# Halves of the first job, a match-replacement router and earlier memsets in an eight-core decoder layer

## The chip, the cores and the metric

The kernel runs on the eight cores of one Trainium2 chip. Each core works on two of the sixteen batches and needs nothing from the others. The time is that of the slowest core, in device microseconds. Before the change it is 67.56 us, the median of three runs (67.21 to 68.07).

## The reference

One decoder layer on x of 16 batches, 128 tokens and 256 features, with 16 heads of 16. In short:

```python
x = layernorm(x + attn(x))                  # own layernorm inside, causal, biases on q, k, v, out
x = layernorm(x + xattn(x, ctx, mask))      # rmsnorm, key mask, sigmoid gate on the output
x = layernorm(x + ffn(x))                   # 8 experts of 64, top 2, plus a shared one

# in ffn
logits = x @ gate_w.T
probs = softmax(logits)
rw, sel = top_k(probs, 2)
rw = rw / rw.sum(-1)
combine = zeros(T, 8).at[arange(T)[:, None], sel].add(rw)
```

All arithmetic is in f32, and softmax subtracts the row maximum. Of equal logits the top two take the one that comes first.

## The kernel before

Each core holds its two batches b = 0 and 1 with 128 tokens on the 128 partitions. The program is written out by hand: every engine has its own list of calls at the end of its block, and that list is its order. Engines wait for each other by semaphores alone. TensorE's list decides most of it, as TensorE is a queue that goes on only when the wait at its head is met.

There are four attention jobs (n, b): n = 0 is self-attention (names with _a), n = 1 cross-attention (names with _b). The sixteen heads lie in four PSUM banks of the tensor S, four heads to a bank r, and bank r is computed from row group r of 32 partitions. The other PSUM tensor is G, with GA and GB for each batch. One job runs like this:

- `maxima_a`, `maxima_b` (L644, L662): TensorE writes the mask pattern into S and adds the products of query and key in bf16 (the high half of the f32 words), all four banks in turn. VectorE's `maxima` (L379) then reduces S to row maxima nm, two banks a call; j = 0 and j = 1 are these two halves.
- `turn_maxima` (L682) transposes nm, and ScalarE's `turned_maxima` copies it to nmt.
- `scores` (L686) computes keys times queries again, in f32 and the other way round, into S; `subtract` (L699) subtracts the maxima by a product with `head_row`, by halves j.
- ScalarE's `weights` (L274) is the exponential, a half j a call, into e.
- `attend` (L711) multiplies with the values, VectorE's `attended` and `normalised` (L384, L390) transpose, divide and transpose to o_t, and `out_a` or `out_b` projects.

The first layernorm of each batch starts with `statistics_x` and `norm_x` on VectorE, with the power -1/2 on GpSimd (`rstd`, L183) between them; `turn_x` on TensorE follows. VectorE works on batch 0 as far as `normed_a` before it takes the statistics of batch 1. GpSimd also writes the patterns `later_key` and `earlier_query` and sets the ones of v_a and v_b (L203 to L205).

In the last stage `router` gives eight logits lg to each token. VectorE finds the two largest (`logits`, L435), and `router_choice` (L444) makes out of them, in six small operations, the mask `chosen` with 0.5 at the two experts, the first one of equals. ScalarE's tanh of the logits less their middle gives the weights, `router_weights` multiplies, `weighted` puts them on the inner values, `turn_inner` transposes these, and `up` projects.

A matmul that only keeps TensorE busy is `keep_clock` (L596), 512 columns of bf16; `clock_first`, `clock_out` and `clock_late` stand in the list as such fillers.

Of the kernel before, what the change touches and what calls it, by code (L numbers as in the profile page):

```python
# [31 lines left out]
OFF = 96  # L32
EXT = P + 2 * OFF
# [5 lines left out]
def decoder_layer(nc, x, ctx_in, mask_in, vecs_in, rows_in, wa_in, wo_a_in, wb_in, wdn_in, wup_in, out):  # L39
    es = ExitStack()  # L40
    with es:
# [9 lines left out]
        def sems(names):  # L51
# [5 lines left out]
        ones = sb("ones", [P, NE])  # L57
# [44 lines left out]
        lg, top8, is_above, is_second, count, taken, chosen, share = (  # L102
            each(n, [P, NE]) for n in "lg top8 is_above is_second count taken chosen share".split())
        mid, above = (each(n, [P, 1]) for n in ("mid", "above"))
# [26 lines left out]
        def job(n, j):  # L131
            return n * NJ + j + 1
# [12 lines left out]

        def query_bank(b, c):
            return bank(0)[:, 0:P] if b == 0 and c == 1 else GB[b][:, c * P:(c + 1) * P]
# [32 lines left out]
        def _(pool):  # L180
# [42 lines left out]
        def _(act):  # L223
# [46 lines left out]
            def turned_maxima(n, b):  # L270
                act.wait_ge(mt_mm[b], n + 1)
                ac.activation(nmt[b][:, :], turned(b), ACT.Copy).then_inc(mt_sb[b], 1)  # L272
# [15 lines left out]
            def router_tanh(b):  # L288
                act.wait_ge(mid_ok[b], 1)
                ac.activation(share[b][:, :], lg[b][:, :], ACT.Tanh, bias=mid[b][:, :]).then_inc(tanh_ok[b], 1)  # L290
# [18 lines left out]
            turned_maxima(0, 0)  # L309
            keys_a(1)  # L310
            weights(0, 0, 0)
            weights(0, 0, 1)
            residual_a(0)
            keys_values_b(0)
            values_a(1)
            turned_maxima(0, 1)
            residual_a(1)
            weights(0, 1, 0)
            weights(0, 1, 1)
            gate_b(0)  # L320
            turned_maxima(1, 0)
            keys_values_b(1)
            weights(1, 0, 0)
            weights(1, 0, 1)
            gate_b(1)
            turned_maxima(1, 1)
# [3 lines left out]
            turned_x2(0)  # L330
            router_tanh(0)
            shared_inner(0)
# [7 lines left out]
            inner(1, 0)  # L340
            inner(1, 1)
            residual_c(1)
# [3 lines left out]
        def _(dve):  # L346
# [88 lines left out]
            def logits(b):  # L435
                dve.wait_ge(lg_mm[b], 1)
                v.tensor_copy(lg[b][:, :], bank(2 * b)[:, BD:BD + NE]).then_inc(lg_sb[b], 1)
                dve.drain()
                v.max(top8[b][:, :], lg[b][:, :])
# [522 lines left out]
```

## Time and profile before

| | before |
|---|---|
| median of 3 runs | 67.56 us (67.21 to 68.07) |
| profiled execution | 67.63 us |
| span of the slowest core (core 1) | 65.2 us (eight cores: 64.3 to 65.2) |
| TensorE busy (PE) | 53.0 us, 81% |
| VectorE busy (DVE) | 42.3 us, 65% |
| ScalarE busy (ACT) | 22.8 us, 35% |
| GpSimd busy (POOL) | 13.5 us, 21% |
| granted TensorE clock, core 1 | 0.986 |

Times in the profile are microseconds from the start of the span; names such as L381 are lines of the kernel before. A matmul of f32 has two records in the trace, so `x16` on such a line means eight matmuls. The end of a matmul is modelled and lies somewhat behind the start of the next one, so the pace is read from start to start. A busy share is a mean over stages, and only the stage in question says what a change in it is worth.

### The profile page before, as it was taken

How to read it: one execution, taken by the hardware profiler on the slowest of the kernel's cores; microseconds unless marked ns; L12 is line 12 of the kernel's file. 1: busy time of each engine (PE TensorE's matmuls, PEld its weight loads, DVE VectorE, ACT ScalarE, POOL GpSimd, SP SyncE). 2: the span in 40 equal slices, each digit the busy share in tenths (PEclk: the TensorE clock that was granted, in tenths of full speed). 3: DMA queues.
4: the chain of work that ended last, by engine and by line, in shares of the span. 5: the costliest groups of instructions: out<-in, count | busy, mean ns of one | idle time of the engine just before them, and what ended most of it. 6: DMA issues, size and time to landing. Idle time of an engine off the chain costs nothing.

```text
span 65.2 us, 1520 instructions; the slowest of 8 cores (64.3 to 65.2 us)
## 1 busy us (share of the span) xinstructions
PE 53.0 (81%) x595; PEld 36.2 (55%) x595; DVE 42.3 (65%) x131; ACT 22.8 (35%) x47; POOL 13.5 (21%) x30
## 2 busy tenths in 40 slices
PE   3997889979989695999987997669499769989400
PEld 1332755758758473959665575444396448758200
DVE  3733596992559957569955599555887834845450
ACT  0092232075700638310079121596224403550000
POOL 5714389960000051000060000003000030002030
PEclk9999999999999999999999999999999999999995
DMA  0879799999400000000000000000000000000022
GB/s 0 138 174 267 230 348 310 317 317 311 175 0 10 0 0 0 0 0 10 0 0 0 0 0 0 10 0 0 0 0 0 0 0 0 0 0 5 0 77 84
DMA packets 2318, 4.54 MB, mean 70 GB/s; under 512 B 516, under 2 KB 1028, under 8 KB 2312
## 3 DMA queue, kind: packets, MB, share of 16 engines
q1 hardware_dynamic: 2016, 4.40, 22.3%
q10 hardware_dynamic: 296, 0.06, 0.5%
q8 instruction: 4, 0.07, 0.4%
q14 instruction: 2, 0.02, 0.1%
HBM read 4.19 MB, written 0.26 MB: 68 GB/s over the span
## 4 chain that ended last, share of the span: by engine, by line
DVE 41%; PE 28%; issue 8%; DVEq 8%; POOL 5%; DMA 5%; POOLq 1%
DVE nm L381 12%; DMA x_in<-in_x 5%; PE G L759 4%; PE S L696 3%; PE G L721 3%; PE G L590 3%; DVE o_t L395 3%; DVE tn L392 3%; DVE xn L355 3%; PE S L640 2%; DVE ut L386 2%; DVEq L387 2%; POOL rs_b L185 2%; DVEq L489 2%; POOL rs_x L185 2%
## 5 line engine op out<-in xcount | busy, mean ns | idle before, releaser
L381 DVE TENSOR_REDUCE nm<-S 128x8 bf16<-128x1024 f32 x8 | 9.3, 1208 | 1.2 <-PE S L657 0.6
L598 PE MATMUL S<-ones_bf 128*128 128x512 bf16 x17 | 6.5, 528 | 1.1 <-DVE ones_bf L498 1.1
L185 POOL TENSOR_TENSOR rs_r<-mv_r,neg_half 128x1 f32<-128x1 f32 x2 | 1.1, 548 | 17.9 <-DVE mv_a L402 17.9
L185 POOL TENSOR_TENSOR rs_b<-mv_b,neg_half 128x1 f32<-128x1 f32 x2 | 1.2, 586 | 17.4 <-DVE mv_b L352 17.4
L276 ACT ACTIVATE e<-S,key_bias 128x1024 f32<-128x1024 f32 x4 | 4.2, 1110 | 1.4 <-PE S L707 1.4
L276 ACT ACTIVATE e<-S 128x1024 f32<-128x1024 f32 x4 | 3.9, 1021 | 2.0 <-PE S L707 2.0
L211 POOL TENSOR_TENSOR rowt<-rowt 64x512 f32<-64x512 f32 (+3 forms) x4 | 4.4, 1097 | 0.6 <-DVE xn L355 0.3
L816 PE MATMUL G<-wup,h_t 128*128 128x256 f32 x16 | 4.3, 379 | 0.0
L598 PEld LDWEIGHTS S<-ones_bf 128*128 128x128 bf16 x17 | 1.9, 124 | 3.7 <-issue 2.4
L386 DVE STREAM_TRANSPOSE ut<-G 128x512 f32<-128x512 f32 x4 | 2.8, 712 | 1.8 <-PE G L721 1.8
L590 PE MATMUL S<-wdn,t 128*128 128x72 f32 (+1 forms) x16 | 3.3, 330 | 0.0
L816 PEld LDWEIGHTS G<-wup,h_t 128*128 128x128 f32 x16 | 2.9, 190 | 0.3
L759 PE MATMUL G<-t,wb 128*128 128x128 f32 x16 | 2.3, 286 | 0.9 <-DVE t L414 0.9
L272 ACT ACTIVATE nmt<-G 128x128 bf16<-128x128 bf16 x4 | 1.1, 277 | 5.4 <-PE G L684 5.4
L185 POOL TENSOR_TENSOR rs_c<-mv_c,neg_half 128x1 f32<-128x1 f32 x2 | 1.1, 548 | 8.7 <-DVE mv_c L352 8.7
L419 DVE TENSOR_TENSOR q_b<-G,parity 128x256 f32<-128x256 f32 x4 | 1.7, 424 | 1.7 <-PE G L759 1.7
L759 PEld LDWEIGHTS G<-t,wb 128*128 128x128 f32 x16 | 1.9, 191 | 1.5 <-issue 0.8
L721 PE MATMUL G<-e,v_b 128*32 128x128 f32 x64 | 2.2, 276 | 0.5 <-ACT e L276 0.5
L590 PEld LDWEIGHTS S<-wdn,t 128*128 128x128 f32 x16 | 2.4, 190 | 0.3
L590 PE MATMUL G<-wb,o_t 128*128 128x256 f32 x8 | 2.1, 388 | 0.5 <-DVE o_t L395 0.5
L355 DVE TENSOR_SCALAR xn<-x_in,mv_x,rs_x 128x256 f32<-128x256 f32 x2 | 1.6, 824 | 1.4 <-POOL rs_x L185 1.4
L584 PE MATMUL G<-c_t,wb 128*128 128x128 f32 x16 | 2.3, 286 | 0.2 <-DVE ut L386 0.2
(152 smaller groups left out, 118.5 us busy)
## 6 DMA issues: line engine op xcount, KB each, us to landing
wb<-in_wb SPq DMA_DIRECT2D x2, 512.0 KB, 7.9
wa<-in_wa SPq DMA_DIRECT2D x3, 256.0 KB, 4.9
wup<-in_wup SPq DMA_DIRECT2D x1, 640.0 KB, 11.9
wdn<-in_wdn SPq DMA_DIRECT2D x1, 584.0 KB, 10.2
x_in<-in_x SPq DMA_DIRECT2D x2, 128.0 KB, 3.7
c_t<-in_ctx SPq DMA_DIRECT2D x1, 256.0 KB, 6.1
wo_a<-in_wo_a SPq DMA_DIRECT2D x1, 256.0 KB, 7.7
wb<-in_wb SPq DMA_DIRECT2D x1, 256.0 KB, 9.2
```

Of the source, the lines that this page charges most:

```text
L185: gp.tensor_tensor(rs[b][:, :], mv[b][:, 1:2], neg_half[:, :], ALU.pow).then_inc(rs_ok[b], 1)
L211: gp.tensor_tensor(rowt[rows, cols], rowt[rows, cols], high(rowt[rows, :])[:, cols], ALU.subtract).then_inc(part_ok, 1)
L276: ac.activation(e[b][:, 2 * j:2 * j + 2, :, :, :].rearrange("p r c a q -> p (r c a q)"), S[:, 2 * j:2 * j + 2, :, :, :].rearrange("p r c a ...
L355: return v.tensor_scalar(dst[b][:, :], y, mv[b][:, 0:1], rs[b][:, :], ALU.subtract, ALU.mult)
L381: v.tensor_reduce(nm[b][:, 2 * j:2 * j + 2, 0:HP], S[:, 2 * j:2 * j + 2, :, :, :].rearrange("p r c a k -> p r (c a) k"), op=ALU.max, axis= ...
L386: v.transpose(ut[b][:, :, :, :, :].rearrange("p a n s d -> p (a n s d)"), GB[b]).then_inc(u_rd[b], 1)
L584: last = mm(dst[:, c * P:(c + 1) * P], w[:, k, c * P:(c + 1) * P], src[:, k, :], start=(k == 0), stop=(k == KC - 1))
L590: last = mm(dst, src[:, k, :], w[:, k, :], start=start and k == 0, stop=(k == KC - 1), skip_group_check=True)
L598: mm(dst.rearrange("p (n k) -> p n k", k=P), ones_bf[:, :], ones_bf[:, :].unsqueeze(1).to_broadcast([P, 4, P]), start=True, stop=True)
L721: last = mm(GB[b][32 * r:32 * r + 32, i:i + P], v_[b][:, NHC * c + 2 * r + a, :, :].rearrange("p s d -> p (s d)"), e[b][:, r, c, a, :], st ...
L759: last = mm(dst[:, 0:P], wb[:, 0, k, c * P:(c + 1) * P], t2[b][:, k, :], start=(k == 0), stop=(k == KC - 1))
L816: last = mm(GA[b][:, 0:D], h_t[b][:, (i + 2) % EC, :], wup[:, i, :], start=False, stop=(i == EC - 1), skip_group_check=True)
```

## The change

1. The four memsets of ones on GpSimd stand ahead of the second `rstd` of `mv_x` instead of behind it.
2. `maxima_a` and `maxima_b` are called once for each half j: mask pattern and products of two banks, then of the other two. Each half waits only for the exponential half that used the same banks.
3. For job (0, 0) `turn_maxima`, `turned_maxima`, `scores` and `subtract` run by halves too. The others keep whole calls.
4. The second half of the query of batch 0 is projected into bank 3 and not into bank 0, and the early clock matmuls go to bank 0.
5. The lists of TensorE, VectorE and ScalarE are in another order.
6. `router_choice` is one match replacement and one compare. lg has six more columns that hold a fill value, and the eight values looked for are the two largest and six fills.

```diff
-            rstd(1, mv_x, rs_x, mvx_ok, rsx_ok)
             for b in range(NB):
                 gp.memset(v_a[b][:, :, 1, :], 1.0)
                 gp.memset(v_b[b][:, :, 1, :], 2.0).then_inc(weight_ok[b], 1)
+            rstd(1, mv_x, rs_x, mvx_ok, rsx_ok)
...
-            return bank(0)[:, 0:P] if b == 0 and c == 1 else GB[b][:, c * P:(c + 1) * P]
+            return bank(3)[:, 0:P] if b == 0 and c == 1 else GB[b][:, c * P:(c + 1) * P]
...
-                v.tensor_scalar(is_second[b][:, :], lg[b][:, :], second, 0.5, ALU.is_equal, ALU.mult)
-                v.tensor_scalar(above[b][:, :], largest, second, 0.5, ALU.is_gt, ALU.mult)
-                v.tensor_scalar(is_above[b][:, :], lg[b][:, :], second, 0.5, ALU.is_gt, ALU.mult)
-                dve.drain()
-                v.tensor_tensor_scan(count[b][:, :], ones[:, :], is_second[b][:, :], above[b][:, :], ALU.mult, ALU.add)
-                dve.drain()
-                v.scalar_tensor_tensor(out=taken[b][:, :], in0=count[b][:, :], scalar=1.0, in1=is_second[b][:, :],
-                                       op0=ALU.is_le, op1=ALU.mult)
-                dve.drain()
-                v.tensor_tensor(chosen[b][:, :], is_above[b][:, :], taken[b][:, :], ALU.add)
-                dve.drain()
+                two_and_fill = top8[b][:, :].rearrange("p (n k) -> p n k", k=NE)[:, :, 0:2]
+                v.match_replace(left[b][:, :], two_and_fill, lg[b][:, :], MARK)
+                dve.drain()
+                v.tensor_scalar(chosen[b][:, :], left[b][:, 0:NE], MARK, 0.5, ALU.is_equal, ALU.mult)
...
+            def query_key(q, k, b, j):
+                for c in range(KC):
+                    for a in range(2):
+                        for r in (2 * j, 2 * j + 1):
+                            g = slice(32 * r, 32 * r + 32)
+                            last = mm(S[:, r, c, a, :], high(q[b][g, c, a, :]), high(k[b][g, c, :]),
+                                      start=False, stop=True, skip_group_check=True)
+                last.then_inc(max_mm[b], 1)
...
+            def maxima_a(b, j):
                 if b == 0:
                     pe.wait_ge(pattern_ok, 3)
                 else:
-                    pe.wait_ge(e_ok[0], job(0, 1))
-                causal(later_key, range(1, NR))
+                    pe.wait_ge(e_ok[0], job(0, j))
+                if b == 0 and j == 1:
+                    pe.wait_ge(qa_sb[b], 2)
+                causal(later_key, (2 * j, 2 * j + 1))
                 pe.wait_ge(ka_sb[b], 1)
                 pe.wait_ge(qa_sb[b], 2)
-                causal(later_key, (0,))
...
+            def scores(n, b, js=(0, 1)):
                 q, k = ((q_a, k_a), (q_b, k_b))[n]
-                pe.wait_ge(nm_ok[b], job(n, 1))
+                banks = range(2 * js[0], 2 * js[-1] + 2)
+                pe.wait_ge(nm_ok[b], job(n, js[-1]))
                 if n == 0:
                     if b == 0:
                         pe.wait_ge(pattern_ok, 4)
-                    causal(earlier_query)
+                    causal(earlier_query, banks)
                 for c in range(KC):
-                    for r in range(NR):
+                    for r in banks:
```

GpSimd's order before, from the select on `earlier_query` on:

```order
L200 AFFINE_SELECT earlier_query<-earlier_query 128x320
L185 TENSOR_TENSOR rs_x<-mv_x,neg_half 128x1
L204 MEMSET v_a 128x16x16
L205 MEMSET v_b 128x16x16
L204 MEMSET v_a 128x16x16
L205 MEMSET v_b 128x16x16
L211 TENSOR_TENSOR rowt<-rowt 64x512
```

And GpSimd's order in the changed kernel:

```order
L205 AFFINE_SELECT earlier_query<-earlier_query 128x320
L208 MEMSET v_a 128x16x16
L209 MEMSET v_b 128x16x16
L208 MEMSET v_a 128x16x16
L209 MEMSET v_b 128x16x16
L190 TENSOR_TENSOR rs_x<-mv_x,neg_half 128x1
L216 TENSOR_TENSOR rowt<-rowt 64x512
```

The four memsets have moved from behind the deviation of batch 1 to between the select and that deviation.

TensorE's order before, from the first maxima to the values that are attended (each row a run of like matmuls; S and G are the PSUM tensors, nm the maxima, t_0 and t_1 the normed inputs of the two batches):

```order
L640 MATMUL S<-later_key,identb 32x512 x16
L657 MATMUL S<-k_a,q_a 128x128 x16
L584 MATMUL G<-t_1,wa 128x128 x4
L594 MATMUL G<-rowt,ones_bf 128x256
L590 MATMUL G<-wa,t_0 128x256 x2
L684 MATMUL G<-identb,nm 128x128
L640 MATMUL S<-earlier_query,identb 32x512 x16
L696 MATMUL S<-q_a,k_a 128x256 x8
L707 MATMUL S<-nmt,head_row 128x128 x16
L619 MATMUL G<-t_1,wa 128x128 x4
```

The changed kernel's order of TensorE from the second half of the first maxima on:

```order
L650 MATMUL S<-k_a,q_a 128x128 x8
L585 MATMUL G<-t_1,wa 128x128 x4
L620 MATMUL G<-t_1,wa 128x128 x4
L595 MATMUL G<-rowt,ones_bf 128x256
L591 MATMUL G<-wa,t_0 128x256 x2
L681 MATMUL G<-identb,nm 64x128 x2
L641 MATMUL S<-earlier_query,identb 32x512 x8
L696 MATMUL S<-q_a,k_a 128x256 x4
L707 MATMUL S<-nmt,head_row 128x128 x8
L641 MATMUL S<-earlier_query,identb 32x512 x8
L696 MATMUL S<-q_a,k_a 128x256 x4
L707 MATMUL S<-nmt,head_row 128x128 x8
```

The query projection of batch 1 (t_1) stands ahead of the turn of the maxima instead of behind the subtraction, and pattern, scores and subtraction come twice with half the matmuls.

VectorE's order in the changed kernel from the middle of the two largest logits (mid) to the weighted inner values (hc), once for each batch:

```order
L448 SCALAR_TENSOR_TENSOR mid<-top,neg_half 128x1
L453 MATCH_REPLACE left<-top,lg 128x14
L455 TENSOR_SCALAR chosen<-left 128x8
L460 SCALAR_TENSOR_TENSOR h<-share,chosen 128x8
L468 TENSOR_TENSOR hc<-h 128x256
```

Where the match replacement and one compare stand now, is_second, above, is_above, count, taken and chosen stood before.

## Rows read from the trace of the kernel before

**Rows 1.** The page: chain of work that ended last, shares by engine.
```profile
DVE 41%; PE 28%; issue 8%; DVEq 8%; POOL 5%; DMA 5%; POOLq 1%
```
**Rows 2.** Timeline, core 1: start us, length us, engine, line, operation, [idle before].
```profile
5.22 0.45 POOL L200 TENSOR_SCALAR_AFFINE_SELECT earlier_query<-earlier_query 128x320 bf16<-128x320 bf16 x1
5.29 0.53 DVE L355 TENSOR_SCALAR xn<-x_in,mv_x,rs_x 128x256 f32<-128x256 f32 x1 [0.74 <-POOL rs_x L185]
...
8.10 0.31 POOL L204 MEMSET v_a<- 128x256 f32 x1
8.18 1.12 DVE L355 TENSOR_SCALAR xn<-x_in,mv_x,rs_x 128x256 f32<-128x256 f32 x1 [0.68 <-POOL rs_x L185]
...
8.85 0.31 POOL L205 MEMSET v_b<- 128x256 f32 x1
```
**Rows 3.** The same timeline on core 6, the same two places of batch 1.
```profile
7.70 0.62 DVE L355 TENSOR_SCALAR xn<-x_in,mv_x,rs_x 128x256 f32<-128x256 f32 x1 [0.68 <-POOL rs_x L185]
...
8.12 0.45 POOL L204 MEMSET v_a<- 128x256 f32 x1
```
**Rows 4.** Timeline of TensorE's matmuls on core 1.
```profile
1.06 4.45 PE L598 MATMUL S<-ones_bf 128*128 128x512 bf16 x10 [1.06 <-DVE ones_bf L498]
...
9.36 0.44 PE L604 MATMUL G<-identf,xn 128*128 128x128 f32 x2 [0.32 <-DVE xn L355]
...
13.42 0.23 PE L684 MATMUL G<-identb,nm 128*128 128x128 bf16 x1 [0.38 <-DVE nm L381]
13.58 0.43 PE L640 MATMUL S<-earlier_query,identb 32*32 32x512 bf16 x16
13.95 1.15 PE L696 MATMUL S<-q_a,k_a 32*128 32x256 f32 x16
14.91 0.41 PE L707 MATMUL S<-nmt,head_row 32*128 32x128 bf16 x16
15.25 1.16 PE L619 MATMUL G<-t,wa 128*128 128x128 f32 x8
...
16.36 1.02 PE L590 MATMUL G<-wa,t 128*128 128x256 f32 x4
17.33 1.08 PE L721 MATMUL G<-e,v_a 128*32 128x128 f32 x32
...
34.34 0.41 PE L748 MATMUL G<-identf,xr 128*128 128x128 f32 x2 [0.37 <-DVE xr L355]
```
**Rows 5.** Timeline of VectorE on core 1: waypoints of the attention jobs.
```profile
11.01 2.36 DVE L381 TENSOR_REDUCE nm<-S 128x8 bf16<-128x1024 f32 x2 [0.60 <-PE S L657]
...
18.48 0.72 DVE L386 STREAM_TRANSPOSE ut<-G 128x512 f32<-128x512 f32 x1 [1.15 <-PE G L721]
...
20.49 2.32 DVE L381 TENSOR_REDUCE nm<-S 128x8 bf16<-128x1024 f32 x2
...
37.48 2.35 DVE L381 TENSOR_REDUCE nm<-S 128x8 bf16<-128x1024 f32 x2 [0.59 <-PE S L677]
...
45.47 0.41 DVE L355 TENSOR_SCALAR x<-y_b,mv_b,rs_b 128x256 f32<-128x256 f32 x1 [0.66 <-POOL rs_b L185]
```
**Rows 6.** Timeline of VectorE on core 1: the router of batch 1.
```profile
55.40 0.22 DVE L441 SCALAR_TENSOR_TENSOR mid<-top,neg_half 128x1 f32<-128x1 f32 x1
...
56.88 0.17 DVE L460 SCALAR_TENSOR_TENSOR h<-share,chosen 128x8 f32<-128x8 f32 x1
```
**Rows 7.** Timeline of TensorE on core 1: the tail.
```profile
53.25 0.44 PE L776 MATMUL G<-identf,x 128*128 128x128 f32 x2 [0.54 <-DVE x L355]
...
57.62 0.44 PE L803 MATMUL G<-identf,hc 128*128 128x128 f32 x2 [0.18 <-DVE hc L468]
...
59.24 1.89 PE L816 MATMUL G<-wup,h_t 128*128 128x256 f32 x8
```
**Rows 8.** Timeline of ScalarE on core 1: exponentials of job (0, 0).
```profile
15.34 1.94 ACT L276 ACTIVATE e<-S 128x1024 f32<-128x1024 f32 x2 [0.86 <-PE S L707]
```
**Rows 9.** Timeline of TensorE on core 3: turn_x of batch 0.
```profile
5.75 0.41 PE L604 MATMUL G<-identf,xn 128*128 128x128 f32 x2 [1.01 <-DVE xn L355]
```

More of the change, by code:

```diff
@@ L101, in decoder_layer @@
         warm = sb("warm", [P, 1])
-        lg, top8, is_above, is_second, count, taken, chosen, share = (
-            each(n, [P, NE]) for n in "lg top8 is_above is_second count taken chosen share".split())
-        mid, above = (each(n, [P, 1]) for n in ("mid", "above"))
+        lg, left = (each(n, [P, NE + 6]) for n in ("lg", "left"))
+        top8 = each("top8", [P, 4 * NE])
+        chosen, share = (each(n, [P, NE]) for n in ("chosen", "share"))
+        mid = each("mid", [P, 1])
         h = each("h", [P, NE * BD + BD + NE + 1])
@@ L289, in router_tanh @@
                 act.wait_ge(mid_ok[b], 1)
[L290 removed]
+                ac.activation(share[b][:, :], lg[b][:, 0:NE], ACT.Tanh, bias=mid[b][:, :]).then_inc(tanh_ok[b], 1)
             def shared_inner(b):
@@ L500, in _ @@
             v.memset(neg_half[:, :], -0.5)
-            v.memset(ones[:, :], 1.0)
             for b in range(NB):
                 v.memset(nm[b][:, :, :], 0.0)
+                v.memset(lg[b][:, :], FILL)
+                v.memset(top8[b][:, :], FILL)
                 v.memset(h[b][:, NE * BD + BD + NE:], 1.0)
@@ L697, in scores, with subtract @@
                            skip_group_check=True)
-            def subtract(n, b):
-                pe.wait_ge(mt_sb[b], n + 1)
+            def subtract(n, b, js=(0, 1)):
+                pe.wait_ge(mt_sb[b], job(n, js[-1]))
                 if n == 0 and b == 0:
                     pe.wait_ge(head_row_ok, 1)
-                for j in range(NJ):
+                for j in js:
                     for hd in range(HP):
@@ L840, in _ @@
             turn_x(1)
-            maxima_a(0)
+            maxima_a(0, 0)
+            maxima_a(0, 1)
             key_a(1)
+            query_a(1)
             value_a(0)
-            turn_maxima(0, 0)
-            scores(0, 0)
-            subtract(0, 0)
-            query_a(1)
+            turn_maxima(0, 0, (0,))
+            turn_maxima(0, 0, (1,))
+            scores(0, 0, (0,))
+            subtract(0, 0, (0,))
+            scores(0, 0, (1,))
+            subtract(0, 0, (1,))
+            maxima_a(1, 0)
             value_a(1)
+            maxima_a(1, 1)
             attend(0, 0)
-            maxima_a(1)
-            key_b(0)
-            value_b(0)
-            out_a(0)
             turn_maxima(0, 1)
@@ L856, in _ @@
             subtract(0, 1)
+            out_a(0)
+            key_b(0)
+            value_b(0)
+            attend(0, 1)
             turn_xr(0)
             query_b(0)
-            attend(0, 1)
+            key_b(1)
+            maxima_b(0, 0)
+            maxima_b(0, 1)
+            out_a(1)
             gate_b(0)
-            maxima_b(0)
-            key_b(1)
-            out_a(1)
             value_b(1)
             turn_maxima(1, 0)
+            clock_out(2)
             scores(1, 0)
+            turn_xr(1)
             subtract(1, 0)
-            turn_xr(1)
-            clock_out(2)
             query_b(1)
-            clock_out(1)
-            maxima_b(1)
+            maxima_b(1, 0)
+            maxima_b(1, 1)
+            attend(1, 0)
             gate_b(1)
-            attend(1, 0)
             turn_maxima(1, 1)
```

101 lines of the change are left out of this document (46 added, 55 removed).

## The prediction

> **What bounds the kernel now.** I read four views in this order. The page's chain of work that ended last comes first: 41% of the span is VectorE and 28% TensorE [rows 1], so neither engine alone is the bound. They hand the work back and forth, and each hand-over counts. Next comes the timeline of GpSimd and VectorE over the first 10 us [rows 2, 3], where one normalisation of batch 1 takes almost three times as long as its like. Third is TensorE's timeline from the first maxima to the second [rows 4], which gives the price of every kind of work that the change cuts or moves. Last are the waypoints of VectorE [rows 5] and the tail [rows 6, 7]. Times are those of core 1, the slowest, on its own clock.
>
> **The memsets ahead of the second deviation.** GpSimd now writes ones into v_a and v_b (four memsets) behind the select on earlier_query and ahead of rs_x of batch 1. Before, they stood behind rs_x of batch 1. Then xn of batch 1 started at 8.18, 0.08 behind the first memset, and took 1.12; it ended 0.14 after the last memset (8.85 + 0.31) [rows 2]. The same form from SBUF takes 0.41 undisturbed [rows 5]. So the four memsets hold VectorE back, and the move gives back 1.12 - 0.41 = 0.71 there. But xn of batch 0 starts at 5.29, 0.07 behind the select, and took 0.53: it ended at 5.82, 0.15 after the select [rows 2], which is the same pattern. The memsets now follow that select at once, and their pitch is (8.85 - 8.10) / 3 = 0.25. If xn of batch 0 is held as xn of batch 1 was, it ends 4 x 0.25 = 1.0 later, at 6.82. All behind it shifts: the statistics of batch 1 stand behind a copy that needs xn of batch 0. On core 6 VectorE got in after two memsets: its xn took 0.62, and a memset was stretched to 0.45 [rows 3]. The shift lies between 0 and 1.0; I take 1.0, since core 1 shows it and one late core is enough to set the time.
> The Trainium skill, SBUF — State Buffer, "Who interferes with whom", says that VectorE in a two-port mode and GpSimd take the shared port pair for a whole instruction, and that the other one fully blocks until the first finishes. By that alone xn of batch 0 would wait for the select only, with no shift, and the time would be 65.6 instead of 66.6. The 1.12 us, through four instructions, agrees with the lock but not with an end after the first of them.
>
> **Halves on TensorE.** Prices from start to start [rows 4]: turning the maxima 0.16, causal pattern 0.37, scores 0.96, subtraction 0.34 (it already runs by halves), query projection with the next bias row 1.11, value projection 0.97; attend about 1.0 (1.08 busy). A projection record of 256 f32 columns takes 0.97 / 4 = 0.24. Sixteen score records of that width took 0.96, a quarter of 16 x 0.24, so four row groups run side by side. A half has two groups: eight records, two abreast, 4 x 0.24 = 0.96. Bounds for half the scores are 0.48 and 0.96; I take 0.9. Half a causal pattern lies between 0.19 and 0.37; I take 0.3. Half the 128-column products I take at 0.17, as the subtraction's half. One half of the first job's block is 0.3 + 0.9 + 0.17 = 1.4. With two turns of 0.15 the block takes 3.1 instead of 1.83 (13.42 to 15.25). Each split maxima block costs about 0.9 instead of 0.7.
>
> **The walk (after; before in brackets).** With xn(0) at 6.82, turn_x, key and query of batch 0 are 1.0 later, and TensorE is free for turn_x(1) at 9.93 [9.36]. xn(1), from 9.18 to 9.6, is no longer waited for. The second half of q_a(0) is ready at about 10.6, and the first half of the products follows at once: the causal patterns are already in place, since the query sits in bank 3 and not in bank 0, and one half has half the products. The first reduction starts at 11.0 [11.01]: the shift is made good here. The second product half ends at 11.3. Then come key_a(1) and query_a(1), 2.0 together, value_a(0) 0.97 and two turns 0.3, to 14.55; two blocks of 1.4 end at 17.35. The exponentials of half 1 run from 17.45 to 18.5, a ScalarE half being about 1.0 [rows 8].
> The first maxima half of batch 1 needs only the first exponential half, so its reduction starts at 17.9 [20.49]. value_a(1) fills TensorE to 18.8, the second half ends at 19.25, and attend(0,0) at 20.3. VectorE frees itself from the two reductions at 20.5. Attended and normalised take 2.0 (18.48 to 20.49 [rows 5]) to 22.55 [20.5]. TensorE turns, scores and subtracts from 20.6 to 22.4, out_a(0) to 23.5, key_b, value_b and attend(0,1) to 26.35, and turn_xr(0) to 26.8. After the copy, query_b(0) runs to 28.4, key_b(1) to 29.4 and the first product half to 29.85; VectorE, with queries_b and normalised done, reduces at 29.9, about where it did. out_a(1), gate_b(0) and value_b(1), at about 1.0 each, hold TensorE to 33.1; a clock matmul and scores take it to 34.45, where turn_xr(1) starts [34.34]. From there the reduction of the last maxima followed after 37.48 - 34.34 = 3.14; one clock matmul (0.2) less makes 2.9. It starts at 37.35 [37.48]. The gain up to here is 0.15. TensorE begins turn_x(1) 0.57 later and has 1.9 more work (1.27 in the block, 0.6 in three maxima), against some 2.6 of waits that the new order closes: the walk leaves only the waits at 20.3, 26.8 and 34.9.
> Moves costed at nothing: residual_a, keys_values_b, gate_b and norm_a stand on engines that are ahead of TensorE in this stretch; if that cover is gone, each delays what follows by its 0.4 to 0.8. Five clock matmuls remain in the tail. The new fills of lg and top8 run while VectorE waits for x_in.
>
> **The router.** Before, mid starts at 55.40 and h at 56.88 [rows 6]: 1.48, with six operations between. After, a match replacement and one compare stand between. The compare costs 0.25 with its drain. The match replacement is not in the trace: from below one short operation, 0.15; from above three, 0.75. I take 0.35, so mid to h is 0.14 + 0.35 + 0.25 = 0.75, about as late as ScalarE's tanh allows. That is 0.75 saved per batch. The Trainium skill, VectorE: DVE Perf Modes, "Two Vector instructions with no wait between them", counts it as two instructions, a value load and the replacement. At 0.25 each, an estimate from that page's count, the replacement would take 0.5 and the sum would grow by 0.15.
> For batch 0 the saving brings x2(1) forward, but TensorE is busy with down(0,1) and up(0,4), and turn_x2(1) gains only about 0.45 (before at 53.25 [rows 7]). From there to the last up, 59.24 + 1.89 = 61.13, it took 7.88. In this lie two waits. The one for hc at 57.62 shows 0.18, and some 0.07 more under the modelled end of the transpose before. Between 57.62 and 59.24 stand four records of 256 columns (0.22 each) and four of 128 (0.13 each), 1.4 of work in 1.62, so 0.2 is waiting for h_t. Both go, since hc(1,0) is ready about when down(1,1) ends. The tail's gain is 0.45 + 0.45, less 0.1 for the waits that stay: 0.8.
>
> **The sum.** 0.15 + 0.8 = 0.95. The profiled execution took 67.63 (span 65.2 plus 2.4 around it), 0.07 above the median of 67.56. That gives 66.7 against it and 66.6 against the median.
>
> **Rivals.**
> A, the forecast: xn(0) is held by all four memsets, 66.6.
> B: VectorE gets in behind the select. For it: core 6 [rows 3]. Against: core 1 shows 1.12, and so do six others of the eight. All after q_a(0) moves up by 1.0, and the time is 65.6.
> C: the split halves cost no more than half the work each (0.48 for scores). Against: the four-abreast reading of [rows 4]. With A it saves 2 x 0.42, so 65.8.
> D, slower: TensorE's clock. The ten warming matmuls end at 5.51; the next work now comes at 6.96, 1.45 later, where it came 0.45 later. The ten took 4.45, about 0.43 for 512 columns, the 1.2 GHz level [rows 4]. Core 3 had 1.01 idle ahead of its turn_x(0), and its transposes still took 0.41, like core 1's at 9.36 [rows 4, 9]. If 1.45 (more on core 3) is too long, work runs at half pace: 2.3 us of full-pace work done so turns 66.6 into 68.9 and decides it, and the 3 us up to the first maxima would give 69.6.
>
> **Numbers.** A 0.58, B 0.22, C 0.13, D 0.07. The time is A's: 66.6. The range reaches down past B and C and up by the dearer halves and replacement, about 1.0: 65.3 to 67.7. What can be told from no change begins at about 2%, so faster means under 66.2 and slower over 68.9. Faster: most of B and C and a tenth of A, 0.36. Slower: most of D, 0.06. Same: 0.58.
>
> **What would show it.** xn(0) at about 1.5 us and xn(1) at 0.41. First reduction at the same distance from the start as before. The halved scores of job (0,0) at 0.9 each. turn_xr(1) near 34.4. mid to h at 0.75. Last up near 60.2. A short xn(0), halves at 0.5, or transposes of over 0.6 in turn_x(0) would make the number wrong.

## The result, and the profile after

The changed kernel takes **68.5 us** (median of 4 runs, 68.31 to 68.9). The kernel before took 67.75 on the same chip. The ratio is 1.019, 95% interval 1.014 to 1.024: 1.9% slower, where 66.6 was forecast. In some executions, whatever the kernel, the cores of a die show a lower granted clock and the time is longer; the medians count such executions and the ratios leave them out, so a ratio is not the quotient of the two medians. The profiled execution took 68.9, its span 66.2, on core 3. Cores 3 and 5 end at 66.2 and 66.1, the other six between 64.6 and 65.2.

The page of the changed kernel, first the busy times and then the shares of the chain [rows 1]:

```profile
PE 56.4 (85%) x596; PEld 39.5 (60%) x596; DVE 41.5 (63%) x128; ACT 23.0 (35%) x48; POOL 13.5 (20%) x30
...
PE 62%; DVE 17%; issue 6%; DMA 4%; POOL 3%; ACT 2%; DVEq 1%; POOLq 1%
```

The chain went through VectorE for 41% and TensorE for 28%. Now TensorE holds 62% of it, on core 3. How much of TensorE's added work lands in the time, this share does not say; the experiments do.

The span falls into five stretches, from one waypoint of VectorE's timeline to the next (core 1 before, core 3 after; starts of the instructions named; z_b is the second layer's result and st_c the statistics of the last layernorm):

| stretch | before | after | difference | forecast |
|---|---|---|---|---|
| xn(0) to first maxima reduction | 5.72 | 6.97 | +1.25 | 0 |
| from there to the reduction of job (1, 1) ("the middle") | 26.47 | 27.72 | +1.25 | -0.12 |
| to z_b of batch 0 | 5.62 | 5.63 | 0 | 0 |
| z_b of batch 0 to the last st_c ("the tail") | 18.07 | 16.76 | -1.31 | -0.8 |
| to the end | 4.0 | 4.1 | 0 | 0 |

Over the eight cores the first stretch takes 5.42 to 6.17 before and 5.87 to 7.07 after; the middle and the stretch behind it agree within 0.02. The lines of z_b and of the last st_c on VectorE, first before, then after:

```profile
43.10 0.42 DVE L424 SCALAR_TENSOR_TENSOR z_b<-gate,G 128x256 f32<-128x256 f32 x1 [1.28 <-PE G L590]
...
61.17 0.43 DVE L350 BATCH_NORM_STATS2 st_c<-G 128x6 f32<-128x256 f32 x1 [1.39 <-PE G L816]
```

```profile
45.37 0.42 DVE L431 SCALAR_TENSOR_TENSOR z_b<-gate,G 128x256 f32<-128x256 f32 x1 [1.28 <-PE G L591]
...
62.13 0.43 DVE L357 BATCH_NORM_STATS2 st_c<-G 128x6 f32<-128x256 f32 x1 [0.52 <-PE G L816]
```

Start of the span, timeline of GpSimd and VectorE, core 3 of the changed kernel [rows 2, 3]:

```profile
4.98 0.45 POOL L205 TENSOR_SCALAR_AFFINE_SELECT earlier_query<-earlier_query 128x320 bf16<-128x320 bf16 x1
5.05 1.54 DVE L362 TENSOR_SCALAR xn<-x_in,mv_x,rs_x 128x256 f32<-128x256 f32 x1 [0.74 <-POOL rs_x L190]
5.38 0.31 POOL L208 MEMSET v_a<- 128x256 f32 x1
...
6.13 0.31 POOL L209 MEMSET v_b<- 128x256 f32 x1
...
9.21 0.41 DVE L362 TENSOR_SCALAR xn<-x_in,mv_x,rs_x 128x256 f32<-128x256 f32 x1 [0.68 <-POOL rs_x L190]
```

The hold of 1.12 has left xn(1) and stands at xn(0), now 1.54 long: it ends at 6.59, 0.15 behind the last memset. It is 1.53 to 1.54 on all eight cores.

TensorE on core 3 of the changed kernel, its first matmuls and the first job's block [rows 4, 9]:

```profile
1.06 4.45 PE L599 MATMUL S<-ones_bf 128*128 128x512 bf16 x10 [1.06 <-DVE ones_bf L498]
...
6.74 0.66 PE L605 MATMUL G<-identf,xn 128*128 128x128 f32 x2 [1.23 <-DVE xn L362]
7.19 1.06 PE L599 MATMUL S<-ones_bf 128*128 128x512 bf16 x2
8.04 1.98 PE L585 MATMUL G<-t,wa 128*128 128x128 f32 x8
...
12.59 1.16 PE L585 MATMUL G<-t,wa 128*128 128x128 f32 x8
...
15.54 0.25 PE L681 MATMUL G<-identb,nm 128*64 128x128 bf16 x2
15.72 0.41 PE L641 MATMUL S<-earlier_query,identb 32*32 32x512 bf16 x8
16.06 1.13 PE L696 MATMUL S<-q_a,k_a 32*128 32x256 f32 x8
...
17.03 0.39 PE L707 MATMUL S<-nmt,head_row 32*128 32x128 bf16 x8
...
18.97 0.41 PE L641 MATMUL S<-later_key,identb 32*32 32x512 bf16 x8
19.31 0.40 PE L650 MATMUL S<-k_a,q_a 32*128 32x128 bf16 x8
19.64 0.29 PE L595 MATMUL G<-rowt,ones_bf 128*128 128x256 bf16 x1
...
22.88 0.22 PE L681 MATMUL G<-identb,nm 128*128 128x128 bf16 x1 [0.40 <-DVE nm L388]
...
28.62 0.44 PE L748 MATMUL G<-identf,xr 128*128 128x128 f32 x2
```

Core 0 of the changed kernel, the same place:

```profile
6.78 0.41 PE L605 MATMUL G<-identf,xn 128*128 128x128 f32 x2 [1.31 <-DVE xn L362]
...
7.80 1.16 PE L585 MATMUL G<-t,wa 128*128 128x128 f32 x8 [0.18 <-ACT t L243]
```

The key, eight records, took 1.98 on core 3, the 1.2 GHz level of the clock, and 1.16 on core 0. Core 5 is like core 3 (transposes 0.66, key 2.05, behind a gap of 1.09). On both the ten warming matmuls had taken 4.45, all of them at the low level, and the granted clock reads 1.00 throughout: nothing in the trace shows the clock fall in the gap. It had not risen before it. Cores 1, 2 and 4 took 4.45 too and yet ran their transposes in 0.41, behind gaps of 0.87, 0.64 and 1.28.

From 9.9 on core 3 is at full pace, and so is the block. A half of the block takes 1.62 (15.72 to 17.34), the block with its turns 3.43 (15.54 to 18.97).

VectorE's waypoints on core 3 of the changed kernel [rows 5, 6]:

```profile
12.02 2.36 DVE L388 TENSOR_REDUCE nm<-S 128x8 bf16<-128x1024 f32 x2 [0.27 <-PE S L650]
...
19.75 1.23 DVE L388 TENSOR_REDUCE nm<-S 128x8 bf16<-128x1024 f32 x1 [3.17 <-PE S L650]
...
22.65 0.71 DVE L393 STREAM_TRANSPOSE ut<-G 128x512 f32<-128x512 f32 x1
...
29.43 0.71 DVE L393 STREAM_TRANSPOSE ut<-G 128x512 f32<-128x512 f32 x1
...
30.40 0.85 DVE L426 TENSOR_TENSOR q_b<-G,parity 128x256 f32<-128x256 f32 x2
...
32.28 2.35 DVE L388 TENSOR_REDUCE nm<-S 128x8 bf16<-128x1024 f32 x2
...
39.74 2.36 DVE L388 TENSOR_REDUCE nm<-S 128x8 bf16<-128x1024 f32 x2 [0.59 <-PE S L650]
...
56.94 0.22 DVE L448 SCALAR_TENSOR_TENSOR mid<-top,neg_half 128x1 f32<-128x1 f32 x1
57.08 0.08 DVE L453 MATCH_VALUE_LOAD left<-top,lg 128x8 f32 x1
57.15 0.16 DVE L453 MATCH_REPLACE8 left<-top,lg 128x14 f32<-128x14 f32 x1
...
57.63 0.17 DVE L460 SCALAR_TENSOR_TENSOR h<-share,chosen 128x8 f32<-128x8 f32 x1
```

The reduction of job (0, 1) comes 7.73 behind the first, earlier than before (9.48 [rows 5]), as the split maxima were to bring. But the one after it comes 12.53 later, where it came 9.57 later, and the last 7.46 later. The attended result of job (0, 0), ut, stands 10.63 behind the first reduction (before 7.47), and queries_b (0.85) now stands between ut of job (0, 1) and its normalisation. mid to h is 0.69.

### The profile page after: what moved, and what is told of

Read it like the earlier page. It is cut to its first block, busy times and chain, and to the rows that moved or that the text cites. A ratio compares the mean times of both kernels' runs of the same rounds, so it can differ in the third digit from the quotient of the medians.

```text
span 66.1 us, 1530 instructions; the slowest of 8 cores (64.6 to 66.2 us)
## 1 busy us (share of the span) xinstructions
PE 56.4 (85%) x596; PEld 39.5 (60%) x596; DVE 41.5 (63%) x128; ACT 23.0 (35%) x48; POOL 13.5 (20%) x30
## 4 chain that ended last, share of the span: by engine, by line
PE 62%; DVE 17%; issue 6%; DMA 4%; POOL 3%; ACT 2%; DVEq 1%; POOLq 1%
PE G L591 15%; PE G L585 7%; PE S L696 6%; DVE nm L388 5%; DMA x_in<-in_x 4%; PE S L591 4%; PE S L641 4%; PE G L759 3%; PE S L650 3%; PE G L816 3%; DVE xn L362 2%; PE G L620 2%; PE G L721 2%; PE G L595 2%; PE G L605 1%
## 5 line engine op out<-in xcount | busy, mean ns | idle before, releaser
L599 PE MATMUL S<-ones_bf 128*128 128x512 bf16 x17 | 7.1, 559 | 1.7 <-DVE ones_bf L498 1.1
L278 ACT ACTIVATE nmt<-G 128x128 bf16<-128x128 bf16 (+1 forms) x5 | 1.4, 273 | 6.2 <-PE G L681 6.2
L696 PE MATMUL S<-q_a,k_a 32*128 32x256 f32 x32 | 3.4, 400 | 0.0
L585 PEld LDWEIGHTS G<-t,wa 128*128 128x128 f32 x16 | 2.8, 260 | 0.8 <-ACT t L243 0.7
L585 PE MATMUL G<-t,wa 128*128 128x128 f32 x16 | 3.2, 362 | 0.0
L288 ACT ACTIVATE gate<-G 128x256 f32<-128x256 f32 x2 | 0.8, 382 | 5.9 <-PE G L591 5.9
```

Of the source, the lines that this page charges most:

```text
L585: last = mm(dst[:, c * P:(c + 1) * P], w[:, k, c * P:(c + 1) * P], src[:, k, :], start=(k == 0), stop=(k == KC - 1))
L599: mm(dst.rearrange("p (n k) -> p n k", k=P), ones_bf[:, :], ones_bf[:, :].unsqueeze(1).to_broadcast([P, 4, P]), start=True, stop=True)
L696: mm(S[:, r, c, :, :], k[b][g, c, :], q[b][g, c, :, :], start=(n == 1 and c == 0), stop=False, skip_group_check=True)
```

## Experiments

The expectations use the same two measures: the middle, and xn(0) to the first reduction. Ratios are to the kernel before, with 95% intervals.

### Where the memsets stand

**a_back**: the changed kernel with the memsets behind the second deviation again.

```diff
+            rstd(1, mv_x, rs_x, mvx_ok, rsx_ok)
             for b in range(NB):
                 gp.memset(v_a[b][:, :, 1, :], 1.0)
                 gp.memset(v_b[b][:, :, 1, :], 2.0).then_inc(weight_ok[b], 1)
-            rstd(1, mv_x, rs_x, mvx_ok, rsx_ok)
```

> The changed kernel with the four memsets put back behind the second deviation. Theory (the memsets hold xn of batch 0 for 1.0 us, and the gap that this leaves ahead of turn_x(0) lets TensorE run at 1.2 GHz on some cores): xn of batch 0 back at 0.53 and xn of batch 1 back at 1.12; first reduction of the maxima about 4.9 behind the start of xn(0) on every core and no core with transposes of 0.66 in turn_x(0) and a key projection of 2 us; time 67.0 to 67.5. Rival (the halves alone make it slower, memsets do not matter): 68.3 to 68.7.

Ratio 0.995 (0.990 to 0.999), 67.13 us. xn(0) 0.53 and xn(1) 1.12 on seven cores, 0.62 on core 3, and the first reduction 5.1 to 5.9 behind xn(0), not 4.9. Cores 3 and 4 still ran their transposes in 0.66, with a key of 1.16 behind them; slow transposes alone are no sign of a slow key. The middle stays at 27.71. So the move of the memsets costs 2.4% in the changed kernel, more than the whole loss, and the rest of the change, longer middle included, gains a little.

**a_early**: memsets ahead of the first deviation, where VectorE waits for GpSimd anyway.

```diff
+            for b in range(NB):
+                gp.memset(v_a[b][:, :, 1, :], 1.0)
+                gp.memset(v_b[b][:, :, 1, :], 2.0).then_inc(weight_ok[b], 1)
             pool.wait_ge(fill_ok, 1)
```

> The changed kernel with the four memsets ahead of the first deviation, where GpSimd waits anyway. Theory: both xn run unhindered, 0.53 and 0.41, TensorE starts turn_x(1) as soon as query_a(0) is through; 66.7 to 67.2, a little below the run with the memsets behind. Rival (memsets do not matter): 68.5, the same as the changed kernel.

Ratio 0.983 (0.979 to 0.988). This ratio rests on the three shortest of ten executions (66.05 to 66.32 us; the median of the ten is 67.15), so it is the least certain of the ratios here. xn 0.53 and 0.41: neither is held. First reduction 4.85 to 5.73 behind xn(0), middle 27.71.

**b_memsets**: the kernel before with the change's move of the memsets alone.

> The kernel before with only the four memsets moved ahead of the second deviation. Theory: xn(0) 1.54, xn(1) 0.41; first reduction of the maxima 0.3 to 0.6 later on cores at full clock and over 1 us later on cores at the slow level; 68.3 to 69.3. Rival (the move helps by the 0.7 of xn(1)): 67.0.

69.29 us, ratio 1.029 (1.022 to 1.037): this part alone makes the kernel slower. xn(0) is 1.54 on all cores. Cores 2, 4, 6 and 7 reach the first reduction 6.20 to 6.21 behind it, cores 0, 1, 3 and 5 after 7.5 to 7.8. TensorE on core 0 of b_memsets, from the last six warming matmuls on, and on core 1:

```profile
2.74 2.18 PE L598 MATMUL S<-ones_bf 128*128 128x512 bf16 x6
6.60 0.41 PE L604 MATMUL G<-identf,xn 128*128 128x128 f32 x2 [1.68 <-DVE xn L355]
...
7.62 2.08 PE L584 MATMUL G<-t,wa 128*128 128x128 f32 x8 [0.18 <-ACT t L238]
```

```profile
2.74 2.77 PE L598 MATMUL S<-ones_bf 128*128 128x512 bf16 x6
6.67 0.66 PE L604 MATMUL G<-identf,xn 128*128 128x128 f32 x2 [1.16 <-DVE xn L355]
...
7.98 2.04 PE L584 MATMUL G<-t,wa 128*128 128x128 f32 x8
```

These are two ways to a slow key. On core 0 the clock had risen during the warming matmuls (six took 2.18, not 2.77); behind the gap of 1.68 the transposes still ran at full pace, and the key fell to the low level, with a granted clock of 0.50 from 8 to 11. Cores 3 and 5 did the same behind 2.00 and 1.50. On core 1 the clock had not risen, as on cores 3 and 5 of the changed kernel, and the granted clock reads 1.00.

**a_warm**: the changed kernel with 13 warming matmuls for 10. Memsets and hold stay; TensorE's gap is shortened and its warming is longer.

```diff
-            keep_clock(bank(0), 10)
+            keep_clock(bank(0), 13)
```

> The changed kernel with 13 warming matmuls instead of 10, memsets where the change has them, so that TensorE is not idle ahead of turn_x(0). Theory of the gap: xn(0) is still held (1.54), but no core runs turn_x(0) and key_a(0) at the slow level; slowest core's span falls from 66.2 to about 65.2, time 67.5. Rival (the level of the clock there does not come from the gap): some cores still at 0.66 for the transposes, 68.5.

Ratio 1.008 (1.004 to 1.012), 67.92 us. TensorE on core 3 of a_warm, xn(0) held 1.54 as before:

```profile
6.72 0.41 PE L605 MATMUL G<-identf,xn 128*128 128x128 f32 x2 [0.38 <-DVE xn L362]
...
7.74 1.16 PE L585 MATMUL G<-t,wa 128*128 128x128 f32 x8 [0.18 <-ACT t L243]
```

No core runs its key at the low level, and spans are 64.7 to 65.5. The run does not tell the shorter gap from the longer warming: cores 2 and 7 kept gaps of 1.34 and 1.18 and stayed at full pace, their clock having risen early (thirteen matmuls in 4.5). But it shows that the slow key is the price. So the stretch's +1.25 has two parts. About 1.1 is the clock on the slowest core (first reduction 6.97 behind xn(0) there, 5.87 on five others of the changed kernel and on seven of a_warm), and 0.15 is left of the hold. Of the other 0.85, b_memsets shows 0.5 made up in the old order already, where xn(1) is freed too (5.72 + 1.0 came out as 6.20); the rest of the change makes up 0.33 (5.87).

**b_early**: the kernel before with the memsets ahead of the first deviation, alone.

> The kernel before with only the four memsets moved, ahead of the first deviation. Theory (they hold whichever xn is due behind them, and here none is): xn 0.53 and 0.41, the first reduction 0.5 to 0.7 sooner behind xn(0) than the 5.7 of before; 66.8 to 67.0. Rival (no gain, since a weight load bounds the start): 67.4.

Ratio 0.9985 (0.995 to 1.002): no gain that can be measured, though xn(1) is 0.41. TensorE on core 6 of b_early, the slowest:

```profile
8.36 0.71 PE L619 MATMUL G<-t,wa 128*128 128x128 f32 x4 [0.87 <-DMA wa<-in_wa]
```

Five cores reach the reduction 5.2 to 5.4 behind xn(0), 0.3 to 0.5 sooner than core 1 before. On core 6 the query of batch 0 waits 0.87 for its weights from HBM, and the reduction comes after 6.33: the rival came true on this core. That query stands ahead of xn(1), so the freed xn(1) is not what exposed the transfer. The kernels here with early memsets have such waits of up to 1.12 (c_halves), a_back and b_router of up to 0.23; whether the memsets' place has a part in that is open.

### The halves

All of these start from a_early (middle 27.71).

**a_block**: turn, scores and subtraction of job (0, 0) whole.

```diff
-            turn_maxima(0, 0, (0,))
-            turn_maxima(0, 0, (1,))
-            scores(0, 0, (0,))
-            subtract(0, 0, (0,))
-            scores(0, 0, (1,))
-            subtract(0, 0, (1,))
+            turn_maxima(0, 0)
+            scores(0, 0)
+            subtract(0, 0)
```

> The changed kernel with the memsets ahead of the first deviation (as in a_early) and job (0, 0) with turn, scores and subtraction whole again. Theory (two row groups abreast cost TensorE twice as long, and TensorE's queue bounds this stretch): the stretch from the turn to the last subtraction falls from 3.4 to about 1.9, the reduction of job (1, 1) follows the first one after 26.2 to 26.6 instead of 27.7, and the time is 64.9 to 65.5. Rival (the halves hide behind ScalarE's exponentials): 66.1 to 66.5, as a_early.

66.2 us, ratio 0.981 (0.977 to 0.985), middle 27.18. TensorE on core 3 of a_block:

```profile
15.64 0.41 PE L706 MATMUL S<-nmt,head_row 32*128 32x128 bf16 x16
...
17.15 0.41 PE L640 MATMUL S<-later_key,identb 32*32 32x512 bf16 x8 [1.09 <-ACT e L282]
```

The whole block leaves a wait of 1.09 for the first exponential half, which the halves had closed. Yet the middle is 0.53 shorter: closing the wait cost more TensorE time than the wait. The middle fell by half of what the theory had, and the time is the rival's; against a_early (0.983) no gain in time can be told.

**a_maxima**: the maxima whole, the block in halves. **a_whole**: both whole.

```diff
-            maxima_a(0, 0)
-            maxima_a(0, 1)
+            maxima_a(0)
...
-            maxima_b(1, 0)
-            maxima_b(1, 1)
+            maxima_b(1)
```

> As a_early, but with the maxima products whole (four row groups in turn, one call a job), job (0, 0) still by halves in turn, scores and subtraction. Theory (the halves of the maxima cost TensorE 0.3 to 0.6 a job more than they bring by an earlier start): 27.7 falls to 26.9 to 27.4, time 65.6 to 66.1. Rival (the early start of the first reduction pays for them): 66.4 to 67.0.

> As a_early, with maxima whole and job (0, 0) whole: what is left of the change is the bank of the query, the order of the lists and the router. Theory (both kinds of halves cost): the reduction of job (1, 1) follows the first after 25.5 to 26.2, time 64.3 to 65.1. Rival (halves cost nothing in sum): 66.3.

a_maxima: ratio 1.004 (0.998 to 1.009), middle 28.25. a_whole: 1.007 (1.002 to 1.011), middle 27.78. The theory that split maxima cost the middle falls: whole maxima lengthen it by 0.54 (27.71 to 28.25), or 0.6 from a_block to a_whole. TensorE on core 0 of a_maxima waits 1.52 for the whole reduction where it waited 0.40 with halves (the line at 22.88 above):

```profile
21.88 0.22 PE L681 MATMUL G<-identb,nm 128*128 128x128 bf16 x1 [1.52 <-DVE nm L388]
```

TensorE's busy time in the middle says what the halves add: 23.36 with everything whole, 24.62 with split maxima (a_block), 25.01 with the split block (a_maxima), 26.25 with both. So the maxima add 1.26 and the block 1.65. Split maxima cost TensorE 1.26 and still shorten the middle, as they bring VectorE's reductions forward. And with everything whole the middle is still 1.3 above that of before (26.47). What is left there of the change is the order of the lists and the bank of the query, and c_bank below shows that the bank costs the middle nothing: with whole calls the new order costs 1.3.

### The router, and the best version

**b_router**: the kernel before with the new router_choice alone.

> The kernel before with the match replacement and the compare alone in place of the six operations. Theory (the router is on the path of the tail twice, of which TensorE takes back a part): mid to h 0.7 instead of 1.48, tail from z_b of batch 0 to the last statistics 0.6 to 0.9 shorter than 18.07, time 66.6 to 66.9. Rival (TensorE bounds the tail and nothing comes of it): 67.4.

66.64 us, ratio 0.989 (0.985 to 0.993). Middle 26.47, mid to h 0.69, tail 16.84 (before 18.07): more than the 0.6 to 0.9 expected.

**b_early_router**: b_router with the memsets ahead of the first deviation, in the order of before, no halves.

> The kernel before with the early memsets and the new router, its list orders untouched. Theory (the middle of the changed kernel is longer for its list orders, 27.8 with everything whole against 26.5, and this kernel keeps the 26.5): 66.0 to 66.3, as fast as a_block or faster. Rival (the two gains overlap): 66.6.

**66.04 us, ratio 0.981 (0.976 to 0.986)**: level with a_block, and faster than both kernels of this case. VectorE's reductions on core 5 of b_early_router:

```profile
11.45 2.36 DVE L383 TENSOR_REDUCE nm<-S 128x8 bf16<-128x1024 f32 x2 [0.60 <-PE S L653]
...
37.92 2.36 DVE L383 TENSOR_REDUCE nm<-S 128x8 bf16<-128x1024 f32 x2 [0.59 <-PE S L673]
```

The middle is 26.47, as before. At the start seven cores reach the first reduction 5.2 to 5.8 behind xn(0), but on core 5, the slowest, it comes after 6.34, with a wait of 0.83 for weights. So the profile does not show what the early memsets add to the router's gain, and the two intervals, 0.976 to 0.986 and 0.985 to 0.993, touch.

**c_bank** adds the change's bank of the query and of the clock matmuls to it, **c_halves** to that the maxima by halves for jobs (0, 0) and (1, 1), whose banks are free early.

> As b_early_router, with the second half of the first query projected into bank 3 and the early clock matmuls in bank 0. Theory: within 0.3 of it, since the causal patterns of one bank wait for the query in either case; 65.8 to 66.3. Rival (the bank is what shortened the start of the changed kernel): 65.5 to 65.8.

> As c_bank, with the maxima products by halves where VectorE waits for them, jobs (0, 0) and (1, 1), and whole in the other two. Theory (a half brings the first reduction forward, and TensorE's 0.3 to 0.6 of added work lies where its queue has room): the first reduction 0.4 sooner, that of (1, 1) at 26.3 to 26.5 behind it, 65.4 to 65.8. Rival (halves cost TensorE what they bring): 66.0 to 66.3.

c_bank 66.46 us, ratio 0.986 (0.980 to 0.991); c_halves 66.25, 0.983 (0.978 to 0.988); middles 26.47 and 26.59. Neither gains, and with the halves no core reaches the first reduction more than 0.1 sooner than the quickest of b_early (5.07 against 5.18), where 0.4 was expected.

### The order

**a_query**: a_block with query_a(1) behind the first subtraction, as before. **b_query**: b_early_router with it ahead of value_a(0), as in the change. The diff shows the move of a_query; b_query makes the reverse one.

```diff
             key_a(1)
-            query_a(1)
             value_a(0)
             turn_maxima(0, 0)
             scores(0, 0)
             subtract(0, 0)
+            query_a(1)
```

> a_block with the query projection of batch 1 moved back behind the subtraction of job (0, 0), where it stood before the change. Theory (placed ahead of the turn it delays the first job by 1.0 and leaves TensorE idle for 1.09 while ScalarE takes the exponentials): the idle time at the first exponential half goes, the reduction of job (1, 1) follows the first after 26.5 to 26.9 instead of 27.2, time 65.5 to 65.9. Rival (other moves of the list cost the time): 27.2 and 66.2, as a_block.

> b_early_router with that one projection moved ahead of value_a(0) and of the turn, as the change has it. Theory: the first job is 1.0 later and TensorE idles while the exponentials run, so the reduction of job (1, 1) follows after 27.2 to 27.5 instead of 26.47, time 66.8 to 67.1. Rival: 26.5 and 66.0.

a_query: 66.21 us, ratio 0.983 (0.977 to 0.990), middle 27.00. b_query: 66.92, 0.992 (0.989 to 0.996), middle 26.81. The direction is the theories', the size in the middle less than half of it. The early query projection costs 0.18 in the one and 0.34 in the other: a part of the 1.3. Taking it back opened a wait elsewhere, here TensorE on core 7 of a_query:

```profile
17.30 0.40 PE L649 MATMUL S<-k_a,q_a 32*128 32x128 bf16 x8 [0.65 <-DVE q_a L380]
```

The last three put the order of before back at two further places of a_block: **a_att** attends job (0, 0) ahead of the maxima of job (0, 1), **a_qb** projects and copies the second layer's query ahead of the attended result of job (0, 1), **a_both** does both.

```diff
 VectorE
-            maxima(0, 1, 0)
-            maxima(0, 1, 1)
             attended(0, 0)
             normalised(0, 0)
+            maxima(0, 1, 0)
+            maxima(0, 1, 1)
...
-            attended(0, 1)
             queries_b(0, 0)
             queries_b(0, 1)
+            attended(0, 1)
 TensorE
-            maxima_a(1, 0)
             value_a(1)
-            maxima_a(1, 1)
             attend(0, 0)
+            maxima_a(1, 0)
+            maxima_a(1, 1)
...
-            attend(0, 1)
             turn_xr(0)
             query_b(0)
+            attend(0, 1)
```

> The kernel a_block (middle stretch, first maxima reduction to that of job (1, 1), 27.18 us; ratio to before 0.981), with the order before put back for the first attended result: value_a(1) and attend(0, 0) ahead of both halves of maxima_a(1), and on VectorE attended and normalised of job (0, 0) ahead of the reductions of job (0, 1). Theory, the late attended result is the root of what the new order costs (ut(0, 0) stands at first reduction + 10.1 in a_block, + 7.5 in before): ut(0, 0) comes back to + 7.3 to 7.7, xr(0) and with it query_b(0) come 1 us or more earlier, and the middle falls to 26.4 to 26.8. Rival, the root is queries_b between attended and normalised of job (0, 1) on VectorE, whose place doesn't change here: the first leg grows by about 2.0 and the second shrinks by as much, and the middle stays within 0.15 of 27.2.

> The kernel a_block (middle 27.18) with the order before put back at the second attended result only: turn_xr(0) and query_b(0) ahead of attend(0, 1) on TensorE, queries_b(0) ahead of attended(0, 1) on VectorE. Theory, the late attended result of job (0, 0) is the root, so xr(0) isn't there sooner: TensorE waits for it ahead of attend(0, 1), ut(0, 1) comes 0.5 to 1.9 later, and the middle is 27.2 to 27.9. Rival, the 0.85 of queries_b between attended and normalised is itself the cost: 26.3 to 26.5.

> The kernel a_block (middle 27.18) with both orders put back, that of a_att and that of a_qb. Theory, these two places are all that the new order costs beside query_a(1): the middle is 26.4 to 26.8, as in the order before (26.47) with 0.18 to 0.34 for the early query_a(1), ratio 0.97 to 0.98. Rival, the places of out_a(0), turn_xr(1), gate_b and clock matmuls carry the cost: the middle stays above 27.0.

The theories fell in all three, and the rivals' numbers in a_att and a_qb; a_both's rival had said only that the middle stays above 27.0; it did, but the places which that rival names were not moved. a_att: ratio 1.063 (1.054 to 1.072), middle 31.5 to 32.8. a_qb: 1.021 (1.016 to 1.026), middle 29.25. a_both: 1.090 (1.084 to 1.097), middle 33.5 to 34.7. TensorE on core 1 of a_att:

```profile
23.81 0.27 PE L680 MATMUL G<-identb,nm 128*128 128x128 bf16 x1 [3.19 <-DVE nm L387]
24.01 0.65 PE L640 MATMUL S<-earlier_query,identb 32*32 32x512 bf16 x16
24.59 2.09 PE L695 MATMUL S<-q_a,k_a 32*128 32x256 f32 x16
```

With attend early, nothing stands between the maxima of job (0, 1) and their turn: out_a(0), key_b(0) and value_b(0), which cover that reduction in the kernel before, stand behind the turn in the new list. TensorE idles 3.19, and its clock falls (scores 2.09 for 1.15, granted clock 0.50 from 23.8 on). In a_qb, core 1, TensorE waits for copies that attend(0, 1) had covered:

```profile
26.53 0.44 PE L747 MATMUL G<-identf,xr 128*128 128x128 f32 x2 [0.90 <-ACT v_b L272]
...
30.56 1.16 PE L584 MATMUL G<-c_t,wb 128*128 128x128 f32 x8 [0.84 <-DVE ut L392]
```

So at these two places the new list needs its own order: what stands there covers waits, and put back alone the order of before uncovers them. Which places carry the 1.3 they do not show.

## Why the prediction was wrong

- **xn(0) held by all four memsets: right.** 1.54 us (forecast 0.53 + 1.0), xn(1) 0.41. b_memsets shows it without the rest of the change, and rival B did not occur. The Trainium skill, SBUF — State Buffer, "Who interferes with whom", says that whichever of VectorE and GpSimd gets the port pair that they share keeps it for a whole instruction, and that the other is blocked. Here the hold outlasted a select and four memsets on all eight cores.
- **The shift made good at the first reduction: right but for the clock.** 0.15 of the 1.0 was left where the clock was up (a_warm, seven cores).
- **Rival D, put at 0.07, came true on the cores that set the time. The step that failed is the reading of [rows 9].** A gap of 1.01 that did no harm on core 3 was carried to 1.45 on all. But core 3 was not like core 1, whose ten warming matmuls took 4.45, all at the low level. On core 3 of the kernel before they took 3.68: its clock was up well ahead of the gap (line below). Its row said nothing of cores whose clock had not risen. Cores 3 and 5 of the changed kernel are such cores; in b_memsets core 1 is one, and three cores that had risen fell behind longer gaps. The price was 1.1, not the 2.3 to 3 of the rival, as the low level ended with the key. The ratio went from 1.019 to 1.008 with a_warm. The warming matmuls on core 3 of the kernel before:

```profile
1.06 3.68 PE L598 MATMUL S<-ones_bf 128*128 128x512 bf16 x10 [1.06 <-DVE ones_bf L498]
```

- **Prices of halves: too low.** Half a pattern took 0.34 (forecast 0.3), half the scores 0.97 (0.9), half a subtraction 0.31 and half the products 0.33 (0.17 each). The block took 3.43 (3.1). Half the scores and half the products take as long as the whole ones, 0.96 and 0.34: two row groups side by side take as long as four, and rival C was off on the other side. The subtraction does not fit this simple picture, as the whole one goes by two banks at a time too and takes 0.34; why a half alone takes 0.31 is open. The split maxima of job (0, 1) took 1.34 in place of 0.7, not 0.9; those of job (1, 0), with another pattern, 0.78 in place of 0.56.
- **"The gain up to here is 0.15": the step that failed most, and by these prices.** The middle came out at 27.72, where the walk had 26.35. The 1.37 can be followed from waypoint to waypoint. From the first reduction to the end of the second product half, where key_a(1) starts (12.59), 0.57 passed (walk 0.3); the block took 0.33 more; from its end to the reduction of job (0, 1) 0.78 passed (0.55); from there to the turn of its maxima, behind the second half, 3.13 (2.7). That is 1.26, all where halves run. From that turn to turn_xr(0) the walk had 5.75 and the trace shows 5.74; queries_b between there and the reduction of job (1, 0) cost 0.11 more than the walk had, and the last leg took 7.46 for 7.45. So the walk's order and waits came out within about 0.1, and the term mis-sized is the halves' price.
- **The balance in that step.** The walk set 1.9 of added work (1.27 block, 0.6 maxima) against some 2.6 of closed waits. By busy time the halves add 2.9 (1.65 and 1.26). TensorE's busy time in the middle went from 23.91 to 26.26, its idle time from 2.56 to 1.46: +2.35 - 1.10 = 1.25. Undoing the halves does not give the 1.25 back (a_whole 27.78), since with whole calls TensorE sits idle for 4.4 of the middle in the new order, in waits that the halves close.
- **Router and tail: right in direction, too small.** mid to h is 0.69 (forecast 0.75): from the value load to the compare 0.30 passed, where I had 0.35. The Trainium skill, VectorE: DVE Perf Modes, "Two Vector instructions with no wait between them", counts two instructions. The trace shows two, at 0.08 and 0.16 and not 0.25 each. The tail gave 1.31 for 0.8. b_router gives 1.23 of it alone: the term mis-sized is what the saving in batch 0 brings forward, 0.73 at turn_x2(1) in place of 0.45; the part behind it gave 0.50 for 0.35.
- **Sum.** 1.1 clock, 0.15 left of the hold, 1.25 middle, -1.3 tail: +1.2. The span grew by 1.0 (65.2 to 66.2), as xn(0) starts 0.24 sooner on core 3. The two profiled executions differ by 1.27; the 0.3 beyond the spans no run explains.

Open: why some cores whose ten warming matmuls all ran at the low level are at full pace behind a gap of 1.28 (core 4) and others not behind 1.09 (core 5), and which places make the new order 1.3 longer with whole calls. Early query_a(1) is 0.18 to 0.34 of it; the two other places tried made it worse, and out_a(0), key_b and value_b ahead of turn_maxima(0, 1) was not tried.

## What to carry to other kernels

Before a GpSimd instruction is moved, look at what VectorE runs there from SBUF to SBUF, and at how long TensorE then idles: the best place here was one where VectorE waits for GpSimd anyway. A row that shows a gap doing no harm holds only for a core in the same state: look at how fast the matmuls ahead of the gap ran. Splitting a group of small matmuls that runs in four row groups into two and two nearly doubled its time here (the block 1.83 to 3.43), and paid only where the half let another engine start sooner: for the maxima (0.54 of the middle), not for the block. Apply the parts of a change one by one before keeping them together: here a router worth 1.1% was hidden under a memset move that cost 2.4%.

## What the runs showed that was not expected

- One VectorE normalisation stayed blocked through five GpSimd instructions in a row, on 8 of 8 cores (1.54). With the memsets behind the deviation it got in early on one core of eight (before and a_back, 0.62) or on two (b_router, 0.62 and 0.87).
- The clock can fall behind a gap with a delay: transposes 0.41 at once, the key behind them 2.08 where it takes 1.16, granted clock 0.50 (b_memsets, core 0). Where the clock had not risen before the gap, the same slow key comes with a granted clock of 1.00 (core 3 of the changed kernel).
- Eight 128-column products in two row groups took 0.33, sixteen in four 0.34; of the transposed scores eight records took 0.97 and sixteen 0.96.
